# Another outer set of seven products, with product 4 nested in the layers with 4096 inputs

**Profiler page.** One profiled execution on the slowest core, in us unless ns is written; L12 is line 12 of the kernel. 1 busy time (PEld: TensorE's weight loads), 2 busy tenths in 40 slices (PEclk: granted clock), 3 DMA queues, 4 the chain that ended last, 5 costly groups with the idle time before them and its releaser, 6 DMA issues.

```text
span 1744.6 us, 31761 instructions; the slowest of 8 cores (1727.2 to 1744.6 us)
## 1 busy us (share of the span) xinstructions
PE 1689.9 (97%) x10131; PEld 999.5 (57%) x10248; DVE 1294.7 (74%) x1897; ACT 362.2 (21%) x743; POOL 125.3 (7%) x168
## 2 busy tenths in 40 slices
PE   5999999999999999999999899999999999979998
PEld 3566666666666545656666446666666456634564
DVE  6977777777878787867777667777776857647775
ACT  4222233333444200000000012222212011100111
POOL 0000000000000100000000000000000111101111
PEclk9999999999999999999999999999999999989999
DMA  8456655555455843766668634444447668886773
GB/s 289 139 159 164 170 170 168 150 155 170 144 184 170 264 146 121 222 190 204 207 206 271 222 121 153 139 156 156 147 157 277 155 160 179 207 242 145 144 168 76
DMA packets 79215, 308.34 MB, mean 177 GB/s; under 512 B 9168, under 2 KB 9168, under 8 KB 75856
## 3 DMA queue, kind: packets, MB, share of 16 engines
q1 hardware_dynamic: 53424, 197.68, 36.5%
q0 software_dynamic: 23360, 74.98, 16.8%
q10 hardware_dynamic: 2272, 33.65, 6.8%
HBM read 239.69 MB, written 74.97 MB: 180 GB/s over the span
## 4 chain that ended last, share of the span: by engine, by line
PE 91%; DMA 4%; DVE 3%; issue 2%; ACT 0%; DVEq 0%; SPq 0%; ACTq 0%
PE ps L740 60%; PE ps L778 29%; DMA sW<-W 3%; PE ps L714 2%; DVE sF L994 1%; DMA sW<-TS 1%; DMA sF<-X 1%; DVE sST L961 0%; PE ps L698 0%; DVE sM L1216 0%; DVE sW L1022 0%; DVE sM L1138 0%; DVE sW L1017 0%; DVE sW L1027 0%; DVE sF L1086 0%
## 5 line engine op out<-in xcount | busy, mean ns | idle before, releaser
L740 PE MATMUL ps<-sF,sW 128*128 128x512 bf16 (+1 forms) x5115 | 1173.9, 380 | 19.7 <-DVE sM L1185 8.6
L740 PEld LDWEIGHTS ps<-sF,sW 128*128 128x128 f16 x5232 | 512.4, 98 | 567.4 <-issue 22.0
L778 PE MATMUL ps<-sF,sW 128*128 128x256 f16 (+1 forms) x3512 | 435.3, 273 | 1.7 <-DVE sW L1022 1.6
L778 PEld LDWEIGHTS ps<-sF,sW 128*128 128x128 f16 x3512 | 343.1, 98 | 95.4 <-issue 4.0
L778 PE MATMUL ps<-sW 128*128 128x256 bf16 x1248 | 159.1, 273 | 6.6 <-DMA sW<-TS 4.1
L1007 DVE TENSOR_TENSOR sW<-sW 128x1024 f16<-128x1024 f16 x230 | 149.2, 682 | 0.1
L1075 DVE TENSOR_TENSOR sW<-sW 128x1024 f16<-128x1024 f16 x208 | 138.4, 686 | 7.0
L778 PEld LDWEIGHTS ps<-sW 128*128 128x128 f16 x1248 | 121.5, 98 | 37.8 <-issue 9.7
L1027 DVE TENSOR_TENSOR sW<-sW 128x2048 f16<-128x2048 f16 x48 | 58.5, 1223 | 88.6 <-PE ps L740 88.6
L1593 ACT ACTIVATE ps<-ps 128x256 f32<-128x256 f32 x118 | 43.4, 368 | 349.9 <-PE ps L778 300.7
L1616 ACT ACTIVATE sM<-ps 128x512 f32<-128x512 f32 x94 | 56.0, 596 | 244.4 <-PE ps L740 128.0
(11 more groups left out here) (63 smaller groups left out, 912.3 us busy)
## 6 DMA issues: line engine op xcount, KB each, us to landing
sW<-W SPq DMA_DIRECT2D x128, 512.0 KB, 5.6
sW<-WC SPq DMA_DIRECT2D x64, 512.0 KB, 6.0
sW<-TS SPq DMA_DIRECT2D x56, 512.0 KB, 5.1
sW<-WX SPq DMA_DIRECT2D x32, 512.0 KB, 7.2
sW<-WZ SPq DMA_DIRECT2D x32, 512.0 KB, 6.9
sW<-WO SPq DMA_DIRECT2D x32, 512.0 KB, 6.2
OUT<-sM POOLq DMA_DIRECT2D x62, 256.0 KB, 5.7
ZS<-sM POOLq DMA_DIRECT2D x16, 512.0 KB, 6.5
```

The source lines that it names most:

```text
L740: mm = e.matmul(ps[bank][:], w[:, k * 128:(k + 1) * 128], x[:, k * TH:(k + 1) * TH], start=(m in (5, 2, 1) and k == 0), stop=(k == nk - 1) ...
L778: mm = e.matmul(ps[bank][:, lo:lo + 256], w[:, k * 128:(k + 1) * 128], x[:, k, :], start=(start and k == 0), stop=(k == n - 1), skip_group ...
```

**Timings so far.**

| what | before |
|---|---|
| time, median of three executions | 1747.87 us (lowest 1745.17 us) |
| span of the profiled execution, slowest core | 1744.6 us |
| spans of the 8 cores | 1727.2 to 1744.6 us |
| TensorE (PE) matmul busy | 1689.9 us, 97% of the span, 10131 instructions |
| VectorE (DVE) busy | 1294.7 us, 74% |
| ScalarE (ACT) busy | 362.2 us, 21% |
| chain of waits, share of the span | PE 91%, DMA 4%, DVE 3%, issue 2% |
| PE busy in the first 60 us | 38.7 us |
| PE busy from 60 to 588 us (layers with 2048 inputs) | 527.9 us |
| DMA moved | 308.34 MB |

**Task.**

```python
def attn(xn):                       # H = 2048, I = 4096, tokens = 8192
    xz = einsum('bsh,ih->bsi', xn, W_in)          # W_in [8192, 2048]
    x, z = split(xz, 2, axis=-1)
    x = einsum('bsk,ik->bsi', x, conv_w)          # conv_w [4096, 4096]
    return einsum('bsi,hi->bsh', (x * D) * silu(z), W_out)    # W_out [2048, 4096]

def ffn(xn):
    h = relu(einsum('bpd,hd->bph', xn, W1) + b1)  # W1 [4096, 2048]
    h = relu(einsum('bpd,hd->bph', h, W2) + b2)   # W2 [4096, 4096]
    return einsum('bpd,od->bpo', h, W3) + b3      # W3 [2048, 4096]

xn = layernorm(x)
out = x + attn(xn) + ffn(xn)
```

**Patch.** The outer level uses another set of seven products. Four weight sums S1 to S4 take the place of five sums, four token forms that of five. Products 1 and 2 use the weights as loaded; products 5, 6, 7 and 3 use S1, S2, S3 and S4; product 4 uses a weight block as loaded and the form T4. In the layers with 4096 inputs products 5, 1, 2 and 4 are nested from the second pair of a layer on (product 4 not in the last pair of all); before, product 1 was nested from the second pair and 5 and 2 from the third. In the layers with 2048 inputs it is 5, 1 and 2 from the second pair on, as before. Product 4 and product 7 of a pair run in the next pair's turn. The sums 1 to 4 of a group are written into the places of its weight blocks. All lists are in a new order, the slots of the weights, forms and output tiles are assigned anew, and the last output tiles go out through accumulating DMA writes.

```diff
-WSUM = {5: (0, 1, ALU.add), 2: (2, 3, ALU.add), 1: (0, 3, ALU.add),
-        6: (2, 0, ALU.subtract), 7: (1, 3, ALU.subtract)}
-XSUM = {1: ("11", "22", ALU.add), 3: ("12", "22", ALU.subtract), 4: ("21", "11", ALU.subtract),
-        6: ("12", "11", ALU.add), 7: ("21", "22", ALU.add)}
+W_IN = {1: 0, 2: 1, 3: 1, 4: 3, 5: 2, 6: 2, 7: 0}
+S_OF = {5: 1, 6: 2, 7: 3, 3: 4}
+T_SUM = {5: ("12", "11"), 6: ("22", 5), 7: ("22", "12"), 4: ("21", 6)}
...
+NEST8 = (5, 1, 2)
+NEST16 = (5, 1, 2, 4)
+def since(q):
+    return q - max(f for f in QFIRST if f <= q)
 def nested(m, q):
+    if q > QL or q < Q0:
+        return False
     if q <= Q1:
-        return q >= Q0
-    since = q - max(f for f in QFIRST if f <= q)
-    return m in DEEP and since >= (1 if m == 1 else 2)
+        return m in NEST8
+    return m in NEST16 and since(q) >= 1 and not (m == 4 and q == QL)
...
+            def product_2(g):
+                if added(2, g // 2):
+                    bank_free(2, g)
+                    product(g, 2, begin=True)
+                else:
+                    e.wait_ge(s_u1, done(g))
+                    product(g, 2)
+            def product_6(g):
+                e.wait_ge(s_u1, done(g))
+                product(g, 6)
+            def product_3(g):
+                e.wait_ge(s_v, done(g))
+                product(g, 3)
+            def product_7(g):
+                e.wait_ge(s_v, done(g))
+                product(g, 7)
+            def product_4(g):
+                e.wait_ge(s_u3, done(g))
+                product(g, 4)
...
+            for q in range(Q0, QL + 1):
+                g0, g1, p = 2 * q, 2 * q + 1, q - 1
+                p0, p1 = 2 * p, 2 * p + 1
+                if q in QFIRST:
+                    product_7(p0)
+                    if nested(4, p):
+                        inner_a(p, 4)
+                        product_7(p1)
+                        inner_b(p, 4)
+                        product_1(g0)
+                        inner_c(p, 4)
+                        product_1(g1)
+                        inner_d(p, 4)
+                    else:
+                        product_7(p1)
+                        product_1(g0)
+                        product_4(p0)
+                        product_1(g1)
+                        product_4(p1)
+                    product_5(g0)
+                    product_2(g0)
+                    product_5(g1)
+                    product_2(g1)
+                    product_6(g0)
+                    product_6(g1)
+                elif nested(4, p):
+                    inner_a(q, 5)
+                    product_7(p0)
+                    inner_b(q, 5)
+                    inner_a(p, 4)
+                    inner_c(q, 5)
+                    product_7(p1)
+                    inner_b(p, 4)
+                    inner_d(q, 5)
+                    inner_a(q, 1)
+                    inner_c(p, 4)
+                    inner_b(q, 1)
+                    inner_d(p, 4)
+                    inner_a(q, 2)
+                    inner_c(q, 1)
+                    inner_b(q, 2)
+                    inner_d(q, 1)
+                    product_6(g0)
+                    inner_c(q, 2)
+                    product_6(g1)
+                    inner_d(q, 2)
+                else:
+                    inner_a(q, 5)
+                    product_7(p0)
+                    inner_b(q, 5)
+                    product_7(p1)
+                    inner_c(q, 5)
+                    inner_a(q, 1)
+                    product_4(p0)
+                    inner_d(q, 5)
+                    inner_b(q, 1)
+                    inner_a(q, 2)
+                    product_4(p1)
+                    inner_c(q, 1)
+                    inner_b(q, 2)
+                    product_6(g0)
+                    inner_d(q, 1)
+                    inner_c(q, 2)
+                    product_6(g1)
+                    inner_d(q, 2)
+                product_3(g0)
+                product_3(g1)
+            product_7(L - 1)
+            product_7(L)
+            product_4(L - 1)
+            product_4(L)
...
+            def sum_1(g):
+                w_landed(e, g, 2)
+                w_landed(e, g, 3)
+                e.tensor_tensor(wblk(g, 2), wblk(g, 2), wblk(g, 3), ALU.add).then_inc(s_s[1], 1)
+            def sum_2(g):
+                w_landed(e, g, 0)
+                used(e, 5, g)
+                e.wait_ge(s_s[1], done(g))
+                e.tensor_tensor(wblk(g, 2), wblk(g, 2), wblk(g, 0), ALU.subtract).then_inc(s_s[2], 1)
+            def sum_3(g):
+                used(e, 1, g)
+                e.wait_ge(s_s[2], done(g))
+                e.tensor_tensor(wblk(g, 0), wblk(g, 3), wblk(g, 2), ALU.subtract).then_inc(s_s[3], 1)
+            def sum_4(g):
+                used(e, 2, g)
+                e.wait_ge(s_s[2], done(g))
+                e.tensor_tensor(wblk(g, 1), wblk(g, 1), wblk(g, 2), ALU.subtract).then_inc(s_s[4], 1)
+            def make_v(g):
+                e.wait_ge(s_m[6], plain(6, g))
+                e.wait_ge(s_p5, done(g))
+                a, b, c = banks(g)
+                e.tensor_tensor(ps[a][:], ps[c][:], e_buf(g), ALU.add).then_inc(s_v, 1)
+            def close_22(g):
+                e.wait_ge(s_u3, done(g))
+                close(g, "22", banks(g)[2], e_buf(g))
+            def close_11(g):
+                if added(2, g // 2):
+                    whole(e, 2, g)
+                    e.wait_ge(s_u1, done(g))
+                    close(g, "11", banks(g)[1], u_buf(g))
+                elif KIND[layer(g)] == "gate":
+                    whole(e, 2, g)
+                    gate(g, "11", ps[banks(g)[1]][:])
+            def close_21(g):
+                if added(4, g // 2):
+                    whole(e, 4, g)
+                    e.wait_ge(s_u3, done(g))
+                    close(g, "21", banks(g)[1], u_buf(g))
+                elif KIND[layer(g)] == "gate":
+                    whole(e, 4, g)
+                    gate(g, "21", ps[banks(g)[1]][:])
+            def copy_p5(g):
+                whole(e, 5, g)
+                written(e, g - 2, "22")
+                e.activation(e_buf(g), ps[banks(g)[0]][:], AF.Copy, bias=0.0, scale=1.0).then_inc(s_p5, 1)
...
+                if nested(4, p):
+                    token_sum(q, 5, 3)
+                    if since(q) == 2:
+                        token_sum(p, 4, 1)
+                        token_sum(p, 4, 2)
+                    inner_sum(p, 4, 1)
+                    token_sum(q, 5, 4)
+                    inner_12(q, 5)
+                    sum_2(g0)
+                    close_22(p0)
+                    inner_sum(p, 4, 2)
+                    inner_22(q, 5)
+                    inner_sum(p, 4, 3)
+                    inner_sum(p, 4, 4)
+                    token_sum(p, 4, 3)
+                    inner_sum(q, 1, 1)
+                    close_22(p1)
+                    inner_sum(q, 1, 2)
+                    inner_12(p, 4)
+                    sum_2(g1)
+                    token_sum(p, 4, 4)
+                    inner_22(p, 4)
+                    close_21(p0)
+                    inner_sum(q, 1, 3)
+                    inner_sum(q, 1, 4)
+                    inner_12(q, 1)
+                    inner_sum(q, 2, 1)
+                    token_sum(q, 1, 3)
+                    close_21(p1)
+                    inner_sum(q, 2, 2)
+                    inner_22(q, 1)
+                    token_sum(q, 1, 4)
+                    inner_sum(q, 2, 3)
+                    inner_sum(q, 2, 4)
+                    token_sum(q, 2, 3)
+                    inner_12(q, 2)
+                    sum_3(g0)
+                    sum_4(g0)
+                    if N <= QL and N not in QFIRST:
+                        sum_1(n0)
+                    make_v(g0)
+                    inner_22(q, 2)
+                    sum_3(g1)
+                    token_sum(q, 2, 4)
+                    if N <= QL and N not in QFIRST:
+                        sum_1(n1)
+                        inner_sum(N, 5, 1)
+                    close_11(g0)
+                    sum_4(g1)
+                    make_v(g1)
+                    close_11(g1)
+                    continue
```

More of the change, by code:

```diff
@@ L127, in plain, with added, by_act @@
     return PLAIN[m][g]
-WSLOT = {}
+def added(m, q):
+    return nested(m, q) or (m == 2 and q == 1)
+def by_act(g, b):
+    kind = KIND[layer(g)]
+    if kind in ("silu", "relu"):
+        return True
+    if kind == "gate":
+        return False
+    return b == "12" or (b in ("11", "21") and not added({"11": 2, "21": 4}[b], g // 2))
+OUT_NO = {b: {} for b in BLOCKS}
+ADD_NO = {b: {} for b in BLOCKS}
+for _b in BLOCKS:
+    for _g in range(2, NG):
+        if by_act(_g, _b):
+            OUT_NO[_b][_g] = len(OUT_NO[_b]) + 1
+        if _b == "22" or (_b in ("11", "21") and added({"11": 2, "21": 4}[_b], _g // 2)):
+            ADD_NO[_b][_g] = len(ADD_NO[_b]) + 1
@@ L133, with ring, ring_val, st_val @@
+RING = 6
+TNO = {}
+for _q in range(GO // 2, QL + 1):
+    for _b in BLOCKS:
```

(212 more changed lines are left out.)

1556 lines of the change are left out of this document (556 added, 1000 removed).

**Effect.** New time over old: 1.0214, so slower.

The changed kernel takes 1783.4 us (median) against 1746.0 us before, a ratio of 1.0214 with a 95% interval of 1.0200 to 1.0228: 37 us slower. Some executions of any kernel (of these two up to 2001.8 us) had one die at a lower clock; the ratios leave them out, and where a profile had one, a core of the other die is read.

The account below looks back on a forecast made before the run. The prediction took the kernel to be bound by TensorE, busy 97% of the span. Its sum was 1748 - 22 (matmul time) + 8 (new waits) + 1 (end) - 3 (layer starts) = 1732 us, range 1712 to 1762.

Parts of the forecast that it names:

- Less matmul time, 22 us: In the layers with 4096 inputs, 27 more nested products at 0.81 us less each: 22 us less.
- 8 us for new waits of TensorE: Allowance for new idle time of TensorE, made after counting VectorE's work in a pair: 8 us more.
- VectorE at 38 of 46 us in a pair: VectorE's work for a pair, in program order: 38 of some 46 us, more in each layer's second pair.
- The strongest way to the other side: VectorE's queue falls behind, TensorE waits 50 us in all, ending at 1775 us; chance of over 2% slower 0.08.
- The layers with 2048 inputs, nothing: These layers keep three nested products, so they were to give no change in time.
- One form fewer at each layer's start, 3 us back: At the start of each layer one token form fewer is made, which may give back 3 us.
- An end through an accumulating store, 1 us: At the kernel's end, the last outputs leave through an accumulating store: 1 us more.

**Why the prediction was wrong.**

The forecast was 1732 us, 16 us less than before; the kernel took 1783.4 us, 37 us more. "Excess" below is the time between the starts of matmuls beyond their columns at 2.4 GHz, read on one core of each kernel. In the order of the forecast's steps:

**Less matmul time, 22 us: right as a count.** Twenty-seven more products are nested, at 0.81 us each. The columns of all matmuls at 2.4 GHz fall from 1658.0 to 1635.0 us, and the median spacing is unchanged, 216 ns for 512 columns and 109 ns for 256. (The Trainium skill, "TensorE: Matmul & The Clock Gate", section "Wait — 56ns, not 53.3ns?", gives columns at 2.4 GHz and about 2.5 ns for each matmul; the trace agrees, with 2.7 and 2.3 ns.)

**8 us for new waits of TensorE: this step failed.** It looked at VectorE alone. The term left out was the loads of token sums that are stored in DRAM (in the tensor TS). The conv_w layer has 48 such loads, 32 before and 36 with product 4 plain there; in the whole kernel it is 87 against 56. Product 4 nested adds two loads and three uses of one ring of four buffers to each pair of the layer. On the profiled core TensorE waited 36.5 us for these loads, 4.1 us before, and its matmuls lost 13.6 us to the half clock, in seven stretches that all stand at such waits; before it was 6.8 us. In the conv_w layer the excess rose from 22.0 to 52.0 us. **This is the main cause of the slower kernel: stored token sums that land late in the conv_w layer once product 4 is nested there.** Making one of the sums anew on VectorE in that layer, and so taking four of eight loads a pair away, took the kernel from 1783.4 to 1753.3 us, though VectorE got 24 operations of 1.22 us more to do; leaving product 4 plain in that layer took it to 1752.5 us. Inside it, 20 us hang on one detail: the buffer of the sum to be loaded was still to be read by a sum that VectorE made late. With that sum exchanged in VectorE's list with a weight sum of the same length, which brought it some 6 us forward, and nothing else changed, the kernel took about 1763 us.

The loads themselves had not become slower. From 690 to 990 us the kernel before had 32 of them, which landed 5.8 us after their issue in the median (DMA share 0.72), and TensorE waited 4.1 us for them; in the changed kernel the 44 landed after 5.4 us (0.67), and it waited 29.3 us. So the loss is not that the queues grew fuller. What the exchange in VectorE's list shows for one load of each pair is that it was issued too shortly before its use; for the others this is argued, not shown.

In the other layers nested product 4 brought nothing either: with it plain in conv_w alone the ratio to the kernel before was 1.0025 (1752.5 us), with it plain everywhere 1.0023 (1749.2 us). Twelve nested products' saving of 10.2 us of columns is paid back there as 14.2 us of excess.

**VectorE at 38 of 46 us in a pair: right as a load.** It is busy 234 of 290 us in the steady part of the W2 layer, 81%, and TensorE has no idle time there. The strongest way to the other side was named as VectorE falling behind, at 1775 us. That its size came near is luck, since the mechanism was another: waits for VectorE, outside the first 60 us, are about 11 us against 15 us before. Where VectorE mattered was as the one who holds a buffer.

**The layers with 2048 inputs, nothing: wrong by 15 us.** I counted columns there and nothing else. In the new outer set product 6 is accumulated upon product 1, which ScalarE must first copy (597 ns), and TensorE had too little other work between product 1 and product 6. Forty-four gaps of 0.29 to 0.57 us ahead of product 6, 13.6 us in all, and two of 1.6 and 1.2 us in the first pair are the price; before there were three gaps of over 0.1 us in these layers, 1.3 us in all. Another order of TensorE and ScalarE brought the excess of these layers from 24.5 to 17.7 us and the kernel from 1783.4 to 1777.4 us. Together with the sum made anew in the conv_w layer it took 1746.4 us, against 1753.3 us without it: as fast as before the change, and no faster.

**One form fewer at each layer's start, 3 us back: wrong in sign.** From 1000 to 1400 us, across the start and end of the W2 layer, the excess rises from 6.2 to 16.7 us. The starts of W2, W_out and W3 now have a gap of 1.5 us, in which TensorE waits for ScalarE, and one of 1.6 us, in which it waits for an inner weight sum; before, there were no such gaps in these layers, and two of about that size (1.6 and 1.7 us) in the conv_w layer.

**An end through an accumulating store, 1 us: mis-sized.** From the last matmul to the end it is 9.2 us, before 5.8 us: 3.4 us more.

What of the loss is not traced to its cause: in the layers with 2048 inputs the 22 gaps (6.4 us in all) that the other order has once a pair, and the two of their first pair; and the waits at the ends of layers, where stored sums, weights and the next layer's token blocks are loaded at once. No run changed these alone.

**What to carry to other kernels.**

Before a product is computed in cheaper pieces, follow the buffers that its pieces come in: for each load, who reads the buffer last, on which engine and where in that engine's list, and how much work lies between that moment and the use. An engine with time to spare can still hold a buffer too long, and moving one 1.22 us operation up its list was worth 20 us here. A small gain for each product (0.81 us of 6.91 us) is gone with one late load of a few us in a pair, above all when the idle time also lowers the clock. Where the same short dependency comes in every pair, take the starts of the matmuls from the trace, since gaps of 0.3 us don't show as waits.

**What the runs showed of the hardware.**

How long the same 512 KB load from TS took to land went by and large with the DMA share of the stretch, not with the number of these loads in it. No run varied either alone.

| stretch | loads | DMA share | us to landing: median, longest |
|---|---|---|---|
| changed kernel, W2, 1050 to 1340 us | 22 | 0.51 | 3.9, 5.3 |
| one sum made anew, conv_w, 690 to 990 us | 23 | 0.61 | 3.8, 22.3 |
| changed kernel, conv_w, 690 to 990 us | 44 | 0.67 | 5.4, 14.2 |
| kernel before, conv_w, 690 to 990 us | 32 | 0.72 | 5.8, 24.8 |
| product 4 plain in conv_w, 690 to 990 us | 33 | 0.75 | 6.7, 23.8 |

The longest of the second, fourth and fifth row are those of a single load near the layer's end. By view of the line that issues the loads, the changed kernel and the kernel before, with what TensorE waited for them:

```profile
L634 SPq DMA_DIRECT2D sW<-TS x44: 319/326/1710, 698.3 to 983.5; - x44
...
  PE ps L845: 29.3, 7
...
DMA to landing us min/median/max: 3.6/5.4/14.2
```

```profile
L515 SPq DMA_DIRECT2D sW<-TS x32: 319/326/600, 704.9 to 942.2; - x32
...
  PE ps L778: 4.1, 2
...
DMA to landing us min/median/max: 3.5/5.8/24.8
```

The Trainium skill, "SBUF — State Buffer", section "The DMA setup-cost knee (why "@ 1 MiB" ≠ asymptote)", has about 2 us and the bytes at 436 GB/s for one transfer, which for 512 KB is an estimate of 3.2 us; the fastest in the changed kernel (3.5 and 3.6 us) are 0.3 to 0.4 us above that, and the median of its conv_w stretch is 2.2 us above it. The margin to leave is what the stretch shows, not what one load alone takes.

On the profiled core of the changed kernel the clock stood at 1.2 GHz for 3.4 to 10.2 us at a time, during and behind idle times of 2.4 to 8.6 us in the middle of a stretch at full clock, so that the 36.5 us of waits for loads cost more than their own length: the matmuls around them lost 13.6 us.

The cores of one execution differ, in part for the same reason. By starts of matmuls, core 3 waited 17.8 us for TS in the conv_w layer and took 1751.6 us, core 2 waited 30.4 us and took 1781.4 us; the excess of that layer, 34.8 against 52.0 us, is 17 of the 30 us between them. It is not the whole rule: core 7 waited as long as core 2 by the view of waits (29.3 us) and took 1773.6 us.
